# Attention's AV products on TensorE: from split 16-bit halves to plain fp32 in column tiles

## The chip, the cores and the metric

The kernel runs on the eight cores of one Trainium2 chip. The metric is the device time of one launch in microseconds, taken from the slowest core. The batch of 32 sequences is shared out, four to a core; every core also works through sequence 0, because a routing decision in the second layer depends on it. The cores do not talk to each other.

## The reference

The input `x` is 32 x 256 x 256 (batch, sequence, feature) in fp32, with a context of the same shape and a mask. Two layers follow each other. Three attentions of 16 heads of 16 features each are computed for a sequence:

- layer 0, self attention with the mask: `p = softmax(q k^T / 4 + (1 - mask) * -1e9)`, `o = p v`, then an output product, a gated context term, a layer norm and a feed-forward part with 1024 hidden features;
- layer 1, causal block-sparse self attention: `p = softmax(where(allowed and causal, q k^T / 16, ...))`, `o = p v`; which 64-wide blocks are allowed is decided by a small router on sequence 0;
- layer 1, cross attention to the context: `p = softmax(q k^T / 4)`, `o = p v`, an output product, a layer norm and a second feed-forward part.

```python
p = jax.nn.softmax(scores, axis=-1)
out = jnp.einsum('bhqk,bhkd->bhqd', p, vh)
```

All of it is fp32, and the kernel keeps about fp32 accuracy. The change touches the second of the two lines above, `p v`, in all three attentions.

## The kernel before

A core works through 13 attentions, in the order of the list `ATTENTIONS`: (0, b) is the first attention of sequence b of this core (b = 0 to 4), (1, b) and (2, b) are the second and third (b = 1 to 4). Each has 16 heads, so there are 208 heads, numbered j. Time is counted in slots. In slot s every engine takes its step of head s minus a fixed lag, and between these steps the pieces that a schedule puts into the slot (layer norms, transposes, q/k/v products, output products, feed-forward parts). Each engine's program is written out in that order; engines wait for each other by semaphores only, and an engine that waits holds up all that stands behind it in its queue.

The steps of head j, before:

- slot j, TensorE `scores` (L875 to L889): two matmuls into `SC[j % 2]`; VectorE `minimum` (L642 to L663) adds the mask and finds the row minimum (the scores are negated).
- slot j+1, ScalarE `exps` (L530 to L541): two exponentials into `PR`, a ring of three.
- slot j+2, TensorE `turn` (L891 to L900): the 128x128 blocks of the probabilities are transposed into the PSUM tile `PT[j % 2]`, four blocks of a head, three in the causal attention, whose fourth is zero.
- slot j+3, ScalarE `high` (L521 to L528) copies `PT` into fp16, `PH`; VectorE `low_half` (L675 to L680) then writes the remainder `PT - PH`, `PL`, and releases `PT`.
- slot j+4, TensorE `products` (L902 to L917): for each block one matmul with the block of `PH` stationary and one with that of `PL`; the moving operand is V, in which three bf16 parts of each head's 16 features and one column of ones stand side by side, 49 columns. The ones give the row sum of the softmax.
- slot j+5, after every fourth head: VectorE `sums` (L665 to L673) takes the reciprocals and adds the three parts; GpSimd `outputs` (L482 to L495) multiplies into `o_tok`.

The V operand is made by piece `v`: ScalarE writes the high part (L570), VectorE the rest (L728), GpSimd the middle and low parts (L472, L474). `AV` is one PSUM bank that is not doubled: the first head of a group of four waits until the sums of the group before were read.

On TensorE a slot runs as scores, pieces, turn, products. Its other work, in the helper `three` (L853 to L858), are products in three fp32r passes over 256 columns each. The only plain fp32 products are those of the start-up (L836 to L842), and the router's.

## Time and profile before

| what | value |
|---|---|
| time, median of 3 runs | 563.39 us (563.16 to 565.35) |
| profiled execution: span of its slowest core, core 5 | 566.4 us (all cores 557.0 to 566.4) |
| TensorE matmul busy | 457.3 us (81%) |
| VectorE busy | 440.2 us (78%) |
| ScalarE busy | 386.9 us (68%) |
| GpSimd busy | 199.2 us (35%) |
| first scores of head 0 / first scores of the last attention | 46.0 us / 487.3 us from the start |

The span runs from the first to the last instruction of a core in one profiled execution; no other time is given for that execution, and its span lies 3.0 us above the median of the timed runs. Busy time is a union of instructions. For TensorE the end of a matmul is modelled and holds its way through the array, so a busy TensorE need not be a full one; how close matmuls follow each other is read from their starts in the timeline. A row of the windows view has the stretch (us from the span's start), its length, then the busy time and the instructions of TensorE's matmuls, TensorE's weight loads, VectorE, ScalarE and GpSimd, and at its end the mean granted clock of TensorE (1.00 is 2.4 GHz), the share of the DMA engines and GB/s. A row of a group of instructions has line, engine, operation, output and inputs, shapes and count, then busy us, mean ns, and the engine's idle time before them with what ended it.

### The profile page before, as it was taken

The numbers are of one execution on the slowest core, as the hardware profiler recorded it, in microseconds if no ns is written. First come the engines' busy times: TensorE is split into PE (matmuls) and PEld (weight loads), VectorE is DVE, ScalarE is ACT, GpSimd is POOL, SyncE is SP. The second block draws the span as 40 slices with busy tenths as digits, with TensorE's granted clock in tenths as the row PEclk, the third lists the DMA queues.
The fourth block names the chain that finished last, engine by engine and source line by source line (L and its number), as shares of the span: only waits on it lengthen the run. The fifth ranks groups of instructions, "written<-read, shape, count | busy, mean of one in ns | idle before, by whom it ended". The sixth has DMA issues, their size and how long they took to land.

```text
span 566.4 us, 13278 instructions; the slowest of 8 cores (557.0 to 566.4 us)
## 1 busy us (share of the span) xinstructions
PE 457.3 (81%) x4598; PEld 422.4 (75%) x4598; DVE 440.2 (78%) x1319; ACT 386.9 (68%) x888; POOL 199.2 (35%) x251
## 2 busy tenths in 40 slices
PE   3837878799789979979978778887789787988756
PEld 3737857689788978978878677776689686877746
DVE  2755999978889988988878999899876989587220
ACT  2344787778658768768668788688787877877312
POOL 2340242443344444424435323232434333312313
PEclk9965678979979979989989998899899989998959
DMA  7596832320230220220210413030402303000000
GB/s 191 126 185 153 144 97 65 86 67 20 57 94 20 57 75 2 58 74 2 66 49 2 105 32 100 16 104 24 113 20 65 87 25 89 2 21 1 19 1 19
DMA packets 56001, 35.88 MB, mean 63 GB/s; under 512 B 6016, under 2 KB 52096, under 8 KB 55936
## 3 DMA queue, kind: packets, MB, share of 16 engines
q1 hardware_dynamic: 51760, 27.44, 19.7%
q10 hardware_dynamic: 4176, 7.60, 5.7%
q8 instruction: 37, 0.61, 0.5%
q14 instruction: 28, 0.23, 0.1%
HBM read 13.53 MB, written 1.05 MB: 26 GB/s over the span
## 4 chain that ended last, share of the span: by engine, by line
PE 47%; DVE 27%; ACT 10%; issue 9%; DMA 4%; POOL 3%; POOLq 0%; DVEq 0%; ACTq 0%; SPq 0%; PEldq 0%
PE T L856 9%; PE PT L898 9%; PE T L858 8%; PE T L857 8%; DVE PL L679 6%; PE SC L887 4%; DVE xhat L706 4%; DVE PR L659 4%; PE AV L914 3%; PE T L938 3%; ACT hf L581 3%; DVE bn L690 3%; ACT PR L540 2%; DVE nmax L653 2%; PE T L836 2%
## 5 line engine op out<-in xcount | busy, mean ns | idle before, releaser
L527 ACT ACTIVATE PH<-PT 128x512 f16<-128x512 f32 (+1 forms) x208 | 117.1, 563 | 48.3 <-PE PT L898 47.1
L898 PE MATMUL PT<-ident,PR 128*128 128x128 f32 x768 | 131.6, 295 | 18.2 <-DVE PL L679 15.3
L679 DVE TENSOR_TENSOR PL<-PT,PH 128x512 f16<-128x512 f32 (+1 forms) x208 | 133.6, 642 | 14.6 <-ACT PH L527 14.5
L540 ACT ACTIVATE PR<-PR,nmax 128x256 f32<-128x256 f32 (+1 forms) x288 | 123.1, 479 | 6.6 <-DVE nmax L659 5.8
L898 PEld LDWEIGHTS PT<-ident,PR 128*128 128x128 f32 x768 | 96.3, 152 | 29.6 <-issue 25.8
L887 PE MATMUL SC<-KS,QS 96*128 96x256 bf16 (+1 forms) x416 | 82.4, 282 | 5.1 <-ACT PR L540 4.8
L856 PE MATMUL T<-XH,WH 128*128 128x256 f32 x232 | 77.1, 332 | 3.4 <-DVE XL L712 1.7
L914 PE MATMUL AV<-V,PH 128*128 128x49 bf16 x768 | 71.6, 191 | 7.3 <-DVE osum L672 7.1
L479 POOL TENSOR_TENSOR hl<-hf,hh 128x512 fp32r<-128x512 f32 x36 | 46.3, 1285 | 78.7 <-ACT hh L587 78.7
L857 PE MATMUL T<-XL,WH 128*128 128x256 f32 x232 | 70.3, 303 | 0.0
L914 PE MATMUL AV<-V,PL 128*128 128x49 bf16 x768 | 70.0, 188 | 0.0
L858 PE MATMUL T<-XH,WL 128*128 128x256 f32 x232 | 69.9, 301 | 0.0
L659 DVE CUSTOM_DVE_ANT_0 PR<-SC,mask_add 128x256 f32<-128x256 f32 x160 | 60.6, 415 | 10.6 <-PE SC L887 10.5
L914 PEld LDWEIGHTS AV<-V,PH 128*128 128x128 f16 x768 | 61.1, 100 | 10.2 <-DVE osum L672 10.1
L463 POOL CAST parts<-rest 128x512 bf16<-128x512 f32 x26 | 16.8, 646 | 113.3 <-DVE rest L736 113.3
L914 PEld LDWEIGHTS AV<-V,PL 128*128 128x128 f16 x768 | 53.0, 101 | 3.7
L856 PEld LDWEIGHTS T<-XH,WH 128*128 128x128 f32 x232 | 49.7, 214 | 7.6 <-ACT hf L581 3.5
L540 ACT ACTIVATE PR<-SC,nmax 128x256 f32<-128x256 f32 x128 | 54.2, 484 | 1.4 <-DVE nmax L653 1.4
L938 PE MATMUL T<-ident,xhat 128*128 128x128 f32 x92 | 17.9, 326 | 42.4 <-DVE xhat L706 41.1
L552 ACT ACTIVATE XH<-T 128x512 fp32r<-128x512 f32 x36 | 21.4, 595 | 44.3 <-PE T L938 44.3
L653 DVE TENSOR_REDUCE nmax<-SC 128x2 f32<-128x512 f32 x64 | 43.6, 682 | 9.4 <-PE SC L887 8.8
L857 PEld LDWEIGHTS T<-XL,WH 128*128 128x128 f32 x232 | 49.6, 214 | 0.0
(127 smaller groups left out, 1103.5 us busy)
## 6 DMA issues: line engine op xcount, KB each, us to landing
QS<-parts SPq DMA_DIRECT2D x156, 64.0 KB, 2.8
KS<-parts SPq DMA_DIRECT2D x156, 64.0 KB, 2.7
X<-weights ACTq DMA_DIRECT2D x18, 256.0 KB, 6.7
ctx_tok<-ctx_in SPq DMA_DIRECT2D x9, 256.0 KB, 3.1
hf<-weights ACTq DMA_DIRECT2D x6, 256.0 KB, 6.0
X<-x SPq DMA_DIRECT2D x5, 256.0 KB, 3.7
mask_add<-mask SPq DMA_DIRECT2D x5, 256.0 KB, 2.9
stage<-weights ACTq DMA_DIRECT2D x5, 256.0 KB, 6.3
```

Source lines behind the costliest of these rows:

```text
L479: pool.tensor_tensor(hl[n % 2][:, :, :], hf[:, :, :], hh[n % 2][:, :, :], ALU.subtract).then_inc(sem("h_low"), 1)
L527: act.activation(PH[j % RING_T][:, blocks(a), :], PT[j % 2][:, blocks(a), :], ACT.Copy).then_inc(sem("p_high"), 1)
L540: ins = act.activation(probs, scored, ACT.Exp, bias=nmax[:, j % RING_P, qt:qt + 1], scale=-1.0)
L653: dve.tensor_reduce(nmax[:, j % RING_P, :], SC[j % 2][:, :, :], axis=AX.X, op=ALU.min).then_inc(sem("min_done"), 1)
L659: ins = dve.tensor_tensor_reduce(out=PR[:, j % RING_P, qt, 0:n], in0=SC[j % 2][:, qt, 0:n], in1=added[:, qt, 0:n], scale=1.0, scalar=3.4e3 ...
L679: dve.tensor_tensor(PL[j % RING_T][:, at, :], PT[j % 2][:, at, :], PH[j % RING_T][:, at, :], ALU.subtract).then_inc(sem("p_low"), 1)
L856: pe.matmul(out, sh, mh, start=first, stop=False, skip_group_check=not lone)
L857: pe.matmul(out, sh, ml, start=False, stop=False, skip_group_check=not lone)
L858: return pe.matmul(out, sl, mh, start=False, stop=last, skip_group_check=not lone)
L887: ins = pe.matmul(SC[j % 2][:, qt, 0:n], QS[r][:, h8, qt * P:(qt + 1) * P], KS[r][:, h8, 0:n], start=True, stop=True)
L898: ins = pe.transpose(PT[j % 2][:, block_of(kc, qt), :], PR[:, j % RING_P, qt, kc * P:(kc + 1) * P], ident[:, :])
L914: ins = pe.matmul(AV[:, qt * GROUP + h % GROUP, :], half[j % RING_T][:, block_of(kc, qt), :], V[g % 2][:, kc, h, :], start=(kc == 0 and ha ...
```

## The change

V is kept in fp32, one part of 16 features and the column of ones: 17 columns. It becomes the stationary operand, and the turned probabilities, copied once in fp32 to `PK`, the moving one, up to 256 query columns at a time. The output is then turned: features on partitions, queries on columns. Heads i of a group of four write to partitions 32*(i % 4), that is, to four different column tiles of the array. `products` works on two heads at once, in every second slot, alternating the heads for each half of the keys: four matmuls for a pair. In the causal attention the second half of the keys needs only 128 of the query columns.

The copy to `PK` is on ScalarE for three heads of four and on VectorE for the fourth; `PH`, `PL` and their two steps go. After a group of four, VectorE copies the PSUM sums to SBUF (`lift`, slot j+5), TensorE transposes them back with two 128x128 transposes (`lay_back`, end of slot j+5), and VectorE takes the reciprocals and multiplies into `o_tok` (`outputs`, slot j+6); GpSimd no longer takes part. The ring of turned probabilities grows from three to four. The three-way split of V goes. VectorE zeroes `AV` once at the start.

```diff
-VC = 3 * HD + 1
+VC = HD + 1
+COLS = 2 * HD
...
-EXP_LAG, TURN_LAG, SPLIT_LAG, AV_LAG, OUT_LAG = 1, 2, 3, 4, 5
-RING_P, RING_T = 3, 3
-GROUP = 4
+EXP_LAG, TURN_LAG, COPY_LAG, AV_LAG, LIFT_LAG, OUT_LAG = 1, 2, 3, 4, 5, 6
+RING_P, RING_T = 3, 4
+GROUP, PAIR = 4, 2
+COPY_BY_VECTOR = 4
...
-TENSOR_ORDER = ["scores", "pieces", "turn", "products"]
+TENSOR_ORDER = ["scores", "pieces", "turn", "products", "lay_back"]
...
-        V = [sb(f"V{n}", [P, TT, H, VC], BF16) for n in range(2)]
+        V = [sb(f"V{n}", [P, TT, H, VC]) for n in range(2)]
...
-        PH = [sb(f"PH{n}", [P, KC * TT, P], FP16) for n in range(RING_T)]
-        PL = [sb(f"PL{n}", [P, KC * TT, P], FP16) for n in range(RING_T)]
-        osum = sb("osum", [P, TT * GROUP, HD])
+        PK = [sb(f"PK{n}", [P, KC * TT, P]) for n in range(RING_T)]
+        lifted = sb("lifted", [P, S])
...
-        AV = ps("AV", [P, TT * GROUP, VC])
+        AV = ps("AV", [P, 2, S])
...
-        def block_of(kc, qt):
-
-            return qt if kc == 0 else KC * TT - 1 - qt
+        def block_of(a, kc, qt):
+
+            return TT * kc + qt - (a == 1 and kc == 1)
 
         def blocks(a):
             return slice(0, KC * TT - (a == 1))
+
+        def by_vector(j):
+            return j % COPY_BY_VECTOR == COPY_BY_VECTOR - 1
+
+        def copied(j):
+
+            own = sum(by_vector(i) == by_vector(j) for i in range(j + 1))
+            return sem("copied_by_vector" if by_vector(j) else "copied_by_scalar"), own
...
-                elif name == "v":
-                    g = AT[int(k[5]), b]
-                    v = V[g % 2]
-                    pool.wait_ge(*freed(name, k, b))
-                    by_head = rest[BUILT.index((name, k, b)) % 2][:, :, :].rearrange("p t (h f) -> p t h f", f=HD)
-                    pool.tensor_copy(v[:, :, :, HD:2 * HD], by_head).then_inc(sem("v_mid"), 1)
-                    pool.wait_ge(sem("v_mid"), g + 1)
-                    pool.tensor_tensor(v[:, :, :, 2 * HD:3 * HD], by_head, v[:, :, :, HD:2 * HD],
-                                       ALU.subtract).then_inc(sem("v_low"), 1)
                 elif name in ("up0", "up1", "up2", "up3"):
                     n = HIDDEN.index((name, k, b))
                     pool.wait_ge(sem("h_high"), n + 1)
                     pool.tensor_tensor(hl[n % 2][:, :, :], hf[:, :, :], hh[n % 2][:, :, :],
                                        ALU.subtract).then_inc(sem("h_low"), 1)
 
-            def outputs(j):
-                if j % GROUP == GROUP - 1:
-                    a, b = attention(j)
-                    g = j % H // GROUP
-                    pool.wait_ge(sem("o_sum"), j // GROUP + 1)
-
-                    if g == 0 and j >= H:
-                        pa, pb = attention(j - H)
-                        pool.wait_ge(*product("tro", ("ffn0", "mid", "ffn1")[pa], pb))
-                    pool.tensor_tensor(
-                        o_tok[:, :, g * GROUP * HD:(g + 1) * GROUP * HD].rearrange("p t (h f) -> p t h f", f=HD),
-                        osum[:, :, :].rearrange("p (t h) f -> p t h f", h=GROUP),
-                        orec[:, :].rearrange("p (t h) -> p t h", h=GROUP).unsqueeze(3).to_broadcast([P, TT, GROUP, HD]),
-                        ALU.mult).then_inc(sem("o_ready"), 1)
-
-            stream([(outputs, OUT_LAG)], [], piece)
+            stream([], [], piece)
...
-            def high(j):
-
+            def copy_turned(j):
+
+                if by_vector(j):
+                    return
                 a = attention(j)[0]
                 act.wait_ge(sem("turned"), j + 1)
                 if j >= RING_T:
-                    act.wait_ge(sem("av_done"), j - RING_T + 1)
-                act.activation(PH[j % RING_T][:, blocks(a), :], PT[j % 2][:, blocks(a), :],
-                               ACT.Copy).then_inc(sem("p_high"), 1)
+                    act.wait_ge(sem("pair_done"), (j - RING_T) // PAIR + 1)
+                act.activation(PK[j % RING_T][:, blocks(a), :], PT[j % 2][:, blocks(a), :],
+                               ACT.Copy).then_inc(copied(j)[0], 1)
...
-            def sums(j):
+            def lift(j):
 
                 if j % GROUP == GROUP - 1:
-                    dve.wait_ge(sem("av_done"), j + 1)
+                    dve.wait_ge(sem("pair_done"), (j + 1) // PAIR)
+                    if j >= GROUP:
+                        dve.wait_ge(sem("laid_back"), j // GROUP)
+                    dve.tensor_copy(lifted[:, :], AV[:, 0, :]).then_inc(sem("lift_done"), 1)
+
+            def outputs(j):
+
+                if j % GROUP == GROUP - 1:
+                    g, q = j // H, j % H // GROUP
+                    dve.wait_ge(sem("laid_back"), j // GROUP + 1)
                     if j >= GROUP:
                         dve.wait_ge(sem("o_ready"), j // GROUP)
-                    dve.reciprocal(orec[:, :], AV[:, :, 3 * HD])
-                    dve.tensor_reduce(osum[:, :, :], AV[:, :, 0:3 * HD].rearrange("p g (r f) -> p g f r", r=3),
-                                      axis=AX.X, op=ALU.add).then_inc(sem("o_sum"), 1)
-
-            def low_half(j):
+                    laid = AV[:, 1, :].rearrange("p (t h f) -> p t h f", t=TT, h=GROUP)
+                    rec = orec[:, :].rearrange("p (t h) -> p t h", h=GROUP)
+                    dve.reciprocal(rec, laid[:, :, :, HD]).then_inc(sem("reciprocal_done"), 1)
+
+                    if q == 0 and g:
+                        pa, pb = ATTENTIONS[g - 1]
+                        dve.wait_ge(*product("tro", ("ffn0", "mid", "ffn1")[pa], pb))
+                    dve.wait_ge(sem("reciprocal_done"), j // GROUP + 1)
+                    dve.tensor_tensor(
+                        o_tok[:, :, q * GROUP * HD:(q + 1) * GROUP * HD].rearrange("p t (h f) -> p t h f", f=HD),
+                        laid[:, :, :, 0:HD], rec.unsqueeze(3).to_broadcast([P, TT, GROUP, HD]),
+                        ALU.mult).then_inc(sem("o_ready"), 1)
+
+            def copy_turned(j):
+                if not by_vector(j):
+                    return
                 a = attention(j)[0]
-                dve.wait_ge(sem("p_high"), j + 1)
-                at = blocks(a)
-                dve.tensor_tensor(PL[j % RING_T][:, at, :], PT[j % 2][:, at, :], PH[j % RING_T][:, at, :],
-                                  ALU.subtract).then_inc(sem("p_low"), 1)
+                dve.wait_ge(sem("turned"), j + 1)
+                if j >= RING_T:
+                    dve.wait_ge(sem("pair_done"), (j - RING_T) // PAIR + 1)
+                dve.tensor_copy(PK[j % RING_T][:, blocks(a), :], PT[j % 2][:, blocks(a), :]).then_inc(copied(j)[0], 1)
...
-            stream([(sums, OUT_LAG), (minimum, 0), (low_half, SPLIT_LAG)], [], piece)
+            stream([(outputs, OUT_LAG), (lift, LIFT_LAG), (minimum, 0), (copy_turned, COPY_LAG)], [], piece)
...
-                    pe.wait_ge(sem("p_low"), j - 1)
+                    pe.wait_ge(*copied(j - 2))
                 for qt in range(TT):
                     for kc in range(1 if a == 1 and qt == 0 else KC):
-                        ins = pe.transpose(PT[j % 2][:, block_of(kc, qt), :],
+                        ins = pe.transpose(PT[j % 2][:, block_of(a, kc, qt), :],
                                            PR[:, j % RING_P, qt, kc * P:(kc + 1) * P], ident[:, :])
                 ins.then_inc(sem("turned"), 1)
 
             def products(j):
+
+                if j % PAIR != PAIR - 1:
+                    return
                 a = attention(j)[0]
-                g, h = j // H, j % H
-                if h == 0:
-                    pe.wait_ge(sem("v_low"), g + 1)
-                if j % GROUP == 0 and j:
-                    pe.wait_ge(sem("o_sum"), j // GROUP)
-                pe.wait_ge(sem("p_low"), j + 1)
-                for qt in range(TT):
-                    nk = 1 if a == 1 and qt == 0 else KC
-                    for kc in range(nk):
-                        for half in (PH, PL):
-                            ins = pe.matmul(AV[:, qt * GROUP + h % GROUP, :], half[j % RING_T][:, block_of(kc, qt), :],
-                                            V[g % 2][:, kc, h, :], start=(kc == 0 and half is PH),
-                                            stop=(kc == nk - 1 and half is PL))
-                ins.then_inc(sem("av_done"), 1)
+                g = j // H
+                if j % H == PAIR - 1:
+                    pe.wait_ge(*freed("v", f"build{a}", attention(j)[1]))
+                if j % GROUP == PAIR - 1 and j >= GROUP:
+                    pe.wait_ge(sem("o_ready"), j // GROUP)
+                pe.wait_ge(*copied(j - 1))
+                pe.wait_ge(*copied(j))
+                for kc in range(KC):
+                    q0 = P if a == 1 and kc == 1 else 0
+                    first = block_of(a, kc, q0 // P)
+                    for i in (j - 1, j):
+                        at = COLS * (i % GROUP)
+                        turned = PK[i % RING_T][:, first:first + (S - q0) // P, :].rearrange("p b q -> p (b q)")
+                        ins = pe.matmul(AV[at:at + VC, 0, q0:S], V[g % 2][:, kc, i % H, :], turned,
+                                        start=(kc == 0), stop=(kc == KC - 1))
+                ins.then_inc(sem("pair_done"), 1)
+
+            def lay_back(j):
+
+                if j % GROUP == GROUP - 1:
+                    pe.wait_ge(sem("lift_done"), j // GROUP + 1)
+                    for qt in range(TT):
+                        ins = pe.transpose(AV[:, 1, qt * P:(qt + 1) * P], lifted[:, qt * P:(qt + 1) * P], ident[:, :])
+                    ins.then_inc(sem("laid_back"), 1)
...
-            steps = dict(scores=(scores, 0), turn=(turn, TURN_LAG), products=(products, AV_LAG))
+            pe.wait_ge(sem("av_zeroed"), 1)
+            steps = dict(scores=(scores, 0), turn=(turn, TURN_LAG), products=(products, AV_LAG),
+                         lay_back=(lay_back, LIFT_LAG))
```

## Rows read from the trace of the kernel before

**Rows 1.** Page, part 1: busy time of each engine, share of the span, instructions.
```profile
PE 457.3 (81%) x4598; PEld 422.4 (75%) x4598; DVE 440.2 (78%) x1319; ACT 386.9 (68%) x888; POOL 199.2 (35%) x251
```

**Rows 2.** Page, part 4: the chain that ended last, by engine.
```profile
PE 47%; DVE 27%; ACT 10%; issue 9%; DMA 4%; POOL 3%; POOLq 0%; DVEq 0%; ACTq 0%; SPq 0%; PEldq 0%
```

**Rows 3.** Windows, columns as said above: attentions all, (0, 0), (1, 3), (2, 2), tail.
```profile
46.00:522.80 476.80, 403.83 (x4265) 372.97 (x4265) 407.49 (x1240) 358.21 (x831) 172.29 (x215) 0.92 0.23 58
...
46.00:89.30 43.30, 36.19 (x282) 31.90 (x283) 37.74 (x123) 31.01 (x70) 10.65 (x12) 0.66 0.55 125
328.70:355.40 26.70, 21.65 (x237) 18.74 (x234) 24.89 (x104) 21.97 (x56) 8.87 (x14) 0.87 0.24 63
...
416.10:451.30 35.20, 32.05 (x363) 29.95 (x360) 27.53 (x56) 28.46 (x68) 15.02 (x17) 1.00 0.23 61
...
522.80:566.40 43.60, 29.66 (x225) 27.44 (x221) 9.01 (x19) 12.89 (x27) 12.56 (x13) 0.80 0.04 12
```

**Rows 4.** Who waited for whom: total us, times, longest; TensorE waits in the slots.
```profile
PE T L938 <- DVE xhat L706: 41.1, 22, 3.7
PE PT L898 <- DVE PL L679: 15.3, 28, 1.4
PE AV L914 <- DVE osum L672: 7.1, 7, 1.6
```

**Rows 5.** Timeline of TensorE, one head of attention (0, 1): start, us, instruction.
```profile
100.33 0.63 PE L898 MATMUL PT<-ident,PR 128*128 128x128 f32 x4 [0.65 <-DVE PL L679]
100.80 0.19 PE L914 MATMUL AV<-V,PH 128*128 128x49 bf16 x1
100.83 0.18 PE L914 MATMUL AV<-V,PL 128*128 128x49 bf16 x1
...
100.98 0.18 PE L914 MATMUL AV<-V,PL 128*128 128x49 bf16 x1
101.00 0.38 PE L887 MATMUL SC<-KS,QS 96*128 96x256 bf16 x2
```

**Rows 6.** Groups by form: TensorE's AV products and the turns.
```profile
L914 PE MATMUL AV<-V,PH 128*128 128x49 bf16 x768 | 71.6, 191 | 7.3 <-DVE osum L672 7.1
L914 PE MATMUL AV<-V,PL 128*128 128x49 bf16 x768 | 70.0, 188 | 0.0
```

**Rows 7.** Timeline of TensorE, plain fp32 at the low clock, then at the high.
```profile
18.37 1.91 PE L841 MATMUL T<-X,o_tok 128*128 128x256 f32 x4
...
23.19 1.10 PE L841 MATMUL T<-hf,o_tok 128*128 128x256 f32 x4 [0.19 <-DVE o_tok L628]
```

**Rows 8.** Line 841, all records: duration in ns, min/median/max.
```profile
L841 PE MATMUL T<-X,o_tok x8: 379/541/634, 18.4 to 27.8; 128*128 128x256 f32 x8
L841 PE MATMUL T<-hf,o_tok x4: 379/379/454, 23.2 to 23.9; 128*128 128x256 f32 x4
```

**Rows 9.** Groups by form: what leaves VectorE, ScalarE and GpSimd.
```profile
L679 DVE TENSOR_TENSOR PL<-PT,PH 128x512 f16<-128x512 f32 x144 | 98.3, 683 | 12.2 <-ACT PH L527 12.1
L527 ACT ACTIVATE PH<-PT 128x512 f16<-128x512 f32 x144 | 85.9, 597 | 36.2 <-PE PT L898 35.5
...
L679 DVE TENSOR_TENSOR PL<-PT,PH 128x384 f16<-128x384 f32 x64 | 35.3, 552 | 2.4 <-ACT PH L527 2.4
L527 ACT ACTIVATE PH<-PT 128x384 f16<-128x384 f32 x64 | 31.2, 488 | 12.1 <-PE PT L898 11.6
...
L672 DVE TENSOR_REDUCE osum<-AV 128x128 f32<-128x384 f32 x52 | 26.2, 504 | 0.0
...
L728 DVE TENSOR_TENSOR rest<-T,V 128x512 f32<-128x512 f32 x13 | 8.9, 687 | 2.6 <-ACT V L570 2.3
```

**Rows 10.** Groups by form: nearest rows for what comes.
```profile
L552 ACT ACTIVATE XH<-T 128x512 fp32r<-128x512 f32 x36 | 21.4, 595 | 44.3 <-PE T L938 44.3
...
L736 DVE SCALAR_TENSOR_TENSOR rest<-T,bcol,parts 128x256 f32<-128x256 f32 x52 | 22.7, 479 | 19.5 <-ACT parts L561 19.0
...
L659 DVE CUSTOM_DVE_ANT_0 PR<-SC,sparse 128x128 f32<-128x128 f32 x64 | 17.9, 279 | 4.1 <-PE SC L887 3.9
...
L671 DVE RECIPROCAL orec<-AV 128x8 f32<-128x8 f32 x52 | 10.2, 197 | 1.7 <-PE AV L914 1.7
...
L790 DVE COPY X<-keep 128x256 f32<-128x256 f32 x1 | 0.3, 294 | 0.0
```

More of the change, by code:

```diff
@@ L193 @@
 HIDDEN = order(lambda n: n.startswith("up"))
-BUILT = order(lambda n: n in ("qk0", "v", "qk1"))
+BUILT = order(lambda n: n in ("qk0", "qk1"))
 CONTEXTS = order(lambda n: n == "trc")
@@ L594, in _ @@
                 load_unit(n)
-            stream([(high, SPLIT_LAG), (exps, EXP_LAG)], [], piece)
+            stream([(copy_turned, COPY_LAG), (exps, EXP_LAG)], [], piece)
         @block.vector
@@ L720, in piece @@
                         old, old_k, old_b = BUILT[i - 2]
[L721 to L737 removed]
+                        dve.wait_ge(sem("qk_low"), 2 * AT[int(old_k[5]), old_b] + int(old[2]) + 1)
+                    c = int(name[2])
+                    dve.wait_ge(sem("qk_high"), 2 * g + c + 1)
+                    for n, w in enumerate("qk"):
+                        at = BCOL[f"{w}{k[5]}"] + c
+                        ins = dve.scalar_tensor_tensor(left[:, n, :], bank(name, k)[:, n, :], bcol[:, at:at + 1],
+                                                       parts[c][:, 0, n, :], ALU.add, ALU.subtract)
                     ins.then_inc(sem("bank2_freed"), 1)
```

26 lines of the change are left out of this document (5 added, 21 removed).

## The prediction

> **What bounds the kernel now.** I read the engines' busy times first, then the windows by attention, then the chain and the waits. No engine is full: TensorE 81%, VectorE 78%, ScalarE 68% [rows 1]. Over the 13 attentions, 476.8 us, TensorE is busy 403.8, VectorE 407.5, ScalarE 358.2 [rows 3]; so TensorE loses 73 us in waits, 5.6 per attention. The chain is TensorE in 47% and VectorE in 27% [rows 2]. The largest TensorE waits in the slots are for VectorE: 41.1 us for the normalized rows, 15.3 for `PL`, 7.1 for the sums [rows 4]. The kernel is bound by both engines and by the waits between them. Where TensorE was the heavier one, attention (2, 2), it was busy 32.05 of 35.2 us with VectorE at 27.5: 3.15 us of waits are left [rows 3].
>
> **AV on TensorE, what goes.** The groups say 71.6 + 70.0 = 141.6 us busy [rows 6], 0.68 us a head; that is not its price. In the timeline eight AV matmuls start from 100.80 to 100.98 and the next scores at 101.00: 0.20 us a head, 25.5 ns from start to start, though each record is 183 ns long [rows 5]. The remaining 158 ns are way through the array, beside the next one. So what leaves is 0.41 us a pair of heads (16 matmuls), and 12 x 25.5 ns = 0.31 in the causal attention.
>
> **AV on TensorE, what comes.** The trace has plain fp32 products of 256 columns, in the start-up. Six such products leave 8 + 4 = 12 records [rows 8]: an fp32 product is two. Four records take 1.10 us at the high clock, the last being 379 ns long [rows 7, 8]: (1.10 - 0.379) / 3 = 0.24 from start to start, the first of them being longer (454). A record less the way through the array gives 379 - 158 = 0.22. At the low clock (1.91 - 0.634) / 3 = 0.425, half of which is 0.213. I take 0.216, and 0.108 for 128 columns. A pair has four products, eight records:
> - none beside another: 8 x 0.216 = 1.73 us (causal 4 x 0.216 + 4 x 0.108 = 1.30);
> - the two heads wholly beside each other: 0.86 (0.65);
> - in order: A1 | A2 with B1 | B2 with A1' | A2' with B1' | B2', where A and B are the heads and 1 and 2 the records of a product. Records of one head can't overlap (same tile), and starts are in order in every row here. That is five steps: 1.08 us (causal 3 x 0.216 + 2 x 0.108 = 0.86).
> No row shows two column tiles at work, so the first two are the bounds; I take the third, which lies between. More per pair: 1.08 - 0.41 = 0.67 for the 9 x 8 = 72 pairs of the attentions of kinds 0 and 2, 0.56 for the 4 x 8 = 32 causal ones: 48 + 18 = 66 us. `lay_back` adds 104 transposes; four turns take 0.63 us with the last some 0.27 [rows 5], 0.11 each: 11 us. Together +77 (bounds +55 and +138).
>
> The rows show AV matmuls following turns and scores following AV with no gap, as all of them use the whole array [rows 5]. The Trainium skill, in TensorEngine Tiling (Array Packing), Key Properties, says that changing the tiling mode drains TensorE; that speaks against this change, which goes into column tiles and out once per pair. No run shows yet whether it holds.
>
> What a switch could cost is bounded by the way through the array, 0.158 us, and by 0; two per pair are 0 to 33 us. I take half, +17.
>
> The same skill, in TensorE: Matmul & The Clock Gate, Part 3, says that matmuls on different column tiles run side by side, in strict order, and gives 2.38 times for three tiles. An estimate from that page: at the same share, 79%, two heads would take 1.73 / 1.59 = 1.09 us, where my step count gives 1.08.
>
> **VectorE, ScalarE, GpSimd.** VectorE loses `PL`, 98.3 + 35.3 = 133.6, the three-part sum, 26.2, and V's rest, 8.9 [rows 9]. It gains 52 copies of 128x512 out of PSUM: 52 x 0.59 (two of 0.294) = 31, at most 52 x 0.69 = 36; 52 lifts of 128x256, 0.294 to 0.479, say 20; 52 multiplies of 128x128, 0.279, 15; the reciprocals stay [rows 9, 10]. Net -103 us, 8 per attention. ScalarE copied 208 heads in 85.9 + 31.2 = 117 us; the fp32 copy has the same duration (0.595 against 0.597), and it has three in four left: -29 [rows 9, 10]. GpSimd only loses work; it was at 35% [rows 1]. None of this counts directly. What it buys is TensorE's waits. The 73 us should fall: VectorE goes to some 305 of 477, the copy of a head no longer passes through two engines, and `PL` is gone as a releaser. If each attention kept the 3.15 us of (2, 2), 41 would remain; VectorE is freer than it was there, so I take 31 (bounds 20 and 50): -42 (-53 and -23).
>
> **Added waits.** `lay_back` stands last in slot j+5 and waits for `lift`, which is near the front of VectorE's slot j+5. `outputs` waits for `lay_back` at the front of VectorE's slot j+6; behind it stand the minimum, and by it the exponential and the turn two slots later, so there is room while VectorE's work in a slot (some 305 / 208 = 1.5 us) is less than TensorE's (2.3). `products` of the next pair wait for `outputs` at the end of slot j+6, after scores, pieces and turn. I cost these at 0. If that cover were gone, a group would pay lift, reciprocal and multiply, 0.35 + 0.2 + 0.28, 52 times: 43 us; it lies inside the range. Zeroing `AV` hides behind the loads at the start. The last head's output comes one slot later: +1.
>
> **Clock.** TensorE's mean granted clock in the attentions is 0.92, in (0, 0) 0.66 [rows 3]: 16% of 477 us, 76 us, passed at 1.2 GHz instead of 2.4. In (0, 0) TensorE was busy 84% of the time, in (2, 2), at 1.00, 91% [rows 3]. With longer TensorE work and fewer waits some of it should go: -8 (bounds: -20, if most of it goes; +13, if it all stays and 16% of the added 77 runs at half speed).
>
> **Sum.** +77 + 17 - 42 - 8 + 1 = +45. From the profiled execution, 566.4, that is 611; its slowest core lies 3 us above the median of the runs, 563.4, so I predict **609 us**. With the bounds of switch, waits and clock this case has its own range, 575 to 645.
>
> **Rivals.**
> - *The heads don't overlap at all* (the two column tiles run one after another; the change doesn't do what it says). For: records of whole-array fp32 products never do. +138 in place of +77, waits down to 22 since TensorE is near full: +138 + 17 - 51 - 8 + 1 = +97: 660 us.
> - *The heads overlap wholly, TensorE stays the bound*: +55 + 8 - 42 - 8 + 1 = +14, 577 us. For: short stationary loads, 17 columns. Against: the order of the records.
> - *Relief wins, faster*: the place is TensorE's wait for VectorE's normalized rows and `PL`. The heads overlap wholly, switches cost nothing, and the waits fall from 73 to 10: 55 - 63 - 8 + 1 = -15, 548 us. With +55, and the clock's -8, it decides from 73 - 55 + 8 = 26 us of remaining waits, 2.0 per attention. For: VectorE is full in some stretches, 24.9 of 26.7 us in attention (1, 3) [rows 3], and it loses 103 us. Against: (2, 2) kept 3.15 with a VectorE at 78%, from the layer norm's own chain of VectorE, GpSimd, VectorE, which the change leaves as it is.
>
> **How the numbers follow.** Forecast 0.47; no overlap 0.17; full overlap with TensorE the bound 0.18; relief wins 0.18. No change within 0.5% (2.8 us, about what a measurement of this kernel can tell from none) only comes at the border of the last two: 0.04, half from each. That gives faster 0.16, same 0.04, slower 0.80. The range, 552 to 655, leaves out half of the relief case and half of the no-overlap case; the likeliest case's own is 575 to 645.
>
> **What would show it.** In the profile after: AV with 832 records, two per product, of 379 ns for 256 columns; starts of one head's two records 0.216 apart, and the second head's first record right behind the first head's second. If all are 0.216 apart, the first rival holds. A gap of some 0.16 us before the first AV record after a turn, and before what follows, shows the switch. VectorE's busy time near 337, ScalarE's near 358, TensorE's waits near 31 us in the attentions, with the clock there at 0.94 or more. The prediction is wrong if the records are shorter than 379 ns, as a narrow stationary operand might allow, if TensorE's waits stay near 73 because they come from the layer norms' chain, or if the clock falls with 17 columns in use.

## The result, and the profile after

The changed kernel takes 585.56 us (median of 4 runs, 583.46 to 588.43) where the kernel before takes 564.37 us in the same comparison: 1.0369 of it, 95% interval 1.0322 to 1.0416. It is 21 us slower. 609 us and +45 us were forecast. In some executions the cores of one half of the chip show a lower granted clock and take some per cent longer; times and ratios from here on are of the executions without that.

Page, part 1 and the chain of part 4, of the changed kernel (compare [rows 1, 2]):

```profile
PE 507.9 (87%) x3998; PEld 405.9 (69%) x3998; DVE 358.0 (61%) x1203; ACT 365.7 (62%) x836; POOL 155.2 (26%) x173
...
PE 67%; DVE 12%; issue 8%; ACT 6%; DMA 6%; POOL 1%; POOLq 0%; DVEq 0%; ACTq 0%; SPq 0%; PEldq 0%
```

VectorE fell by 82 us (103 were forecast), ScalarE by 21 (29 forecast), GpSimd by 44; TensorE rose by 51 and now makes up 67% of the chain instead of 47%. The windows, all 13 attentions first, then (0, 0), (2, 2) and the tail, are read beside [rows 3]:

```profile
47.10:541.40 494.30, 450.57 (x3673) 354.35 (x3675) 327.61 (x1124) 338.03 (x781) 131.80 (x141) 0.97 0.22 56
...
47.10:91.10 44.00, 37.20 (x237) 27.84 (x237) 33.10 (x116) 29.71 (x68) 8.10 (x8) 0.75 0.54 130
...
431.70:469.60 37.90, 36.97 (x312) 29.99 (x310) 22.50 (x48) 27.39 (x65) 11.68 (x12) 1.00 0.22 57
...
541.40:586.60 45.20, 32.10 (x213) 27.69 (x212) 7.74 (x18) 12.05 (x25) 11.58 (x11) 0.81 0.04 12
```

The attentions take 494.3 us instead of 476.8. TensorE's busy time there went from 403.8 to 450.6 (+46.8), its waits from 73.0 to 43.7 (-29.3), its clock from 0.92 to 0.97. The start before them is 1.1 us longer, the tail 1.6. In (2, 2) only 0.9 us of waits are left of 37.9, where the prediction had taken the old 3.15 as a floor.

The timeline of TensorE, one ordinary pair of heads and one causal pair (start, us; the AV group's duration runs to the end of its last record):

```profile
201.42 0.60 PE L896 MATMUL PT<-ident,PR 128*128 128x128 f32 x4
201.95 1.04 PE L918 MATMUL AV<-PK,V 128*17 128x256 f32 x8
202.93 0.39 PE L885 MATMUL SC<-KS,QS 96*128 96x256 bf16 x2
...
305.06 0.49 PE L896 MATMUL PT<-ident,PR 128*128 128x128 f32 x3
305.48 0.83 PE L918 MATMUL AV<-PK,V 128*17 128x256 f32 x8
306.25 0.34 PE L885 MATMUL SC<-KS,QS 96*128 96x128 bf16 x2
```

Eight records of 379 ns lie in 1.04 us, so the last starts 0.66 us after the first: three steps of 0.22. The eight records take four steps, two by two. The four turns need 4 x 0.108 = 0.43 us but the first AV record starts 0.53 after the first turn: 0.10 is lost. From the first AV record to the next scores 0.98 us pass, 4 x 0.216 = 0.86 and another 0.11. A pair costs 0.10 + 0.98 = 1.08 us; a causal pair 0.10 + 0.77 = 0.87.

Groups by form of the changed kernel:

```profile
L896 PE MATMUL PT<-ident,PR 128*128 128x128 f32 x768 | 122.4, 279 | 8.4 <-DVE PK L687 5.5 <-PE T L856 2.2 <-ACT PR L527 0.5
L918 PE MATMUL AV<-PK,V 128*17 128x256 f32 x704 | 97.7, 392 | 12.2 <-DVE o_tok L675 11.4 <-issue 0.4
...
L687 DVE COPY PK<-PT 128x512 f32<-128x512 f32 x36 | 24.6, 684 | 1.3 <-PE PT L896 1.3
...
L658 DVE COPY lifted<-AV 128x256 f32<-128x256 f32 x52 | 21.8, 420 | 23.2 <-PE AV L918 23.0
```

Its waits on TensorE, beside [rows 4]:

```profile
PE T L949 <- DVE xhat L713: 22.5, 17, 3.7
PE AV L918 <- DVE o_tok L675: 11.4, 13, 2.4
```

The wait for the normalized rows fell from 41.1 to 22.5 us, that for `PL` is gone (the copies on VectorE take 5.5), and the wait of AV for the bank rose from 7.1 to 11.4 [rows 4]. The 768 turns are the same instructions as in the kernel before, where they were busy longer:

```profile
L898 PE MATMUL PT<-ident,PR 128*128 128x128 f32 x768 | 131.6, 295 | 18.2 <-DVE PL L679 15.3 <-PE T L858 2.1
```

122.4 us for 131.6: most of that is the clock. At 2.4 GHz the turns start 108 ns apart, at 1.2 GHz 213 ns. Two views of the stretches of the attentions at 1.2 GHz alone, 14 of them before and 5 after, show how much TensorE work fell into them (first their length in us, then the busy time of each engine):

```profile
sum 80.80, PE 73.60 PEld 66.91 DVE 71.07 ACT 53.50 POOL 14.74; mean PE 5.26 PEld 4.78 DVE 5.08 ACT 3.82 POOL 1.05
...
sum 31.90, PE 28.37 PEld 20.76 DVE 21.96 ACT 17.81 POOL 5.70; mean PE 5.67 PEld 4.15 DVE 4.39 ACT 3.56 POOL 1.14
```

TensorE was busy 73.6 us at the low clock before and 28.4 after. At the high clock that work takes about half, so the clock cost 37 us before and costs 14 now: it gave back some 23 us on these two cores, an estimate from these rows (20 us by the medians of all eight cores).

### The profile page after: what moved, and what is told of

Its sections match the earlier page's. It is cut to its first block, busy times and chain, and to the rows that moved or that the text cites. A ratio compares the mean times of both kernels' runs of the same rounds, so it can differ in the third digit from the quotient of the medians.

```text
span 586.6 us, 11933 instructions; the slowest of 8 cores (577.5 to 586.6 us)
## 1 busy us (share of the span) xinstructions
PE 507.9 (87%) x3998; PEld 405.9 (69%) x3998; DVE 358.0 (61%) x1203; ACT 365.7 (62%) x836; POOL 155.2 (26%) x173
## 3 DMA queue, kind: packets, MB, share of 16 engines
HBM read 13.53 MB, written 1.05 MB: 25 GB/s over the span
## 4 chain that ended last, share of the span: by engine, by line
PE 67%; DVE 12%; issue 8%; ACT 6%; DMA 6%; POOL 1%; POOLq 0%; DVEq 0%; ACTq 0%; SPq 0%; PEldq 0%
PE AV L918 13%; PE PT L896 10%; PE T L854 10%; PE T L856 10%; PE T L855 10%; PE SC L885 7%; DMA X<-weights 3%; PE T L949 3%; DVE xhat L713 2%; PE T L834 2%; DVE bn L697 2%; ACT PR L527 1%; PE AV L927 1%; DVE PR L646 1%; ACT hf L568 1%
## 5 line engine op out<-in xcount | busy, mean ns | idle before, releaser
L896 PE MATMUL PT<-ident,PR 128*128 128x128 f32 x768 | 122.4, 279 | 8.4 <-DVE PK L687 5.5
L514 ACT ACTIVATE PK<-PT 128x512 f32<-128x512 f32 (+1 forms) x156 | 88.0, 564 | 55.4 <-PE PT L896 54.6
L918 PE MATMUL AV<-PK,V 128*17 128x256 f32 (+1 forms) x832 | 104.9, 374 | 12.2 <-DVE o_tok L675 11.4
L896 PEld LDWEIGHTS PT<-ident,PR 128*128 128x128 f32 x768 | 92.3, 145 | 13.0 <-issue 10.9
L885 PE MATMUL SC<-KS,QS 96*128 96x256 bf16 (+1 forms) x416 | 79.3, 273 | 1.2 <-ACT PR L527 1.1
L854 PE MATMUL T<-XH,WH 128*128 128x256 f32 x232 | 73.5, 317 | 2.8 <-DVE XL L719 1.5
L646 DVE CUSTOM_DVE_ANT_0 PR<-SC,mask_add 128x256 f32<-128x256 f32 x160 | 60.9, 418 | 22.8 <-PE SC L885 22.5
L918 PEld LDWEIGHTS AV<-PK,V 128*17 128x17 f32 x832 | 35.0, 98 | 56.0 <-DVE o_tok L675 16.7
L885 PEld LDWEIGHTS SC<-KS,QS 96*128 96x128 bf16 x416 | 33.3, 100 | 40.2 <-issue 27.8
L640 DVE TENSOR_REDUCE nmax<-SC 128x2 f32<-128x512 f32 x64 | 43.8, 685 | 20.5 <-PE SC L885 20.3
L568 ACT ACTIVATE hf<-T,bcol 128x256 f32<-128x256 f32 x72 | 30.2, 470 | 35.8 <-PE T L856 33.1
L646 DVE CUSTOM_DVE_ANT_0 PR<-SC,sparse 128x128 f32<-128x128 f32 (+1 forms) x128 | 40.1, 351 | 13.1 <-PE SC L885 12.8
L855 PEld LDWEIGHTS T<-XL,WH 128*128 128x128 f32 x232 | 46.5, 200 | 0.0
L856 PEld LDWEIGHTS T<-XH,WL 128*128 128x128 f32 x232 | 46.3, 200 | 0.0
```

Of the source, the lines that this page charges most:

```text
L514: act.activation(PK[j % RING_T][:, blocks(a), :], PT[j % 2][:, blocks(a), :], ACT.Copy).then_inc(copied(j)[0], 1)
L568: ins = act.activation(hf[:, j, :], bank(name, k)[:, j, :], ACT.Relu, bias=bcol[:, at:at + 1])
L640: dve.tensor_reduce(nmax[:, j % RING_P, :], SC[j % 2][:, :, :], axis=AX.X, op=ALU.min).then_inc(sem("min_done"), 1)
L646: ins = dve.tensor_tensor_reduce(out=PR[:, j % RING_P, qt, 0:n], in0=SC[j % 2][:, qt, 0:n], in1=added[:, qt, 0:n], scale=1.0, scalar=3.4e3 ...
L854: pe.matmul(out, sh, mh, start=first, stop=False, skip_group_check=not lone)
L855: pe.matmul(out, sh, ml, start=False, stop=False, skip_group_check=not lone)
```

## Experiments

Each run is compared with the kernel before on the same chip, whose median lay between 564.9 and 566.7; ratios are to it.

The start, up to the first scores, takes 39 to 49 us, and differs by several us between the cores of one execution; the slowest core is often one with a long start, so windows of single cores are good to a few us only.

**The order of the products.** Edit of the changed kernel:

```diff
-                for kc in range(KC):
-                    for i in (j - 1, j):
+                for i in (j - 1, j):
+                    for kc in range(KC):
```

> The changed kernel with the four products of a pair in another order: both key halves of the first head, then both of the second; the same eight records, the same two column tiles. In the changed kernel the trace shows the two heads' records 6 ns apart and the next step 216 ns later, four steps a pair. Theory 1 (overlap comes from the order in the instruction stream, which alternates the heads; starts are strictly in order): only one or two of the eight records find the other tile free, seven or six steps instead of four, 0.43 to 0.65 us more a pair in 72 pairs and somewhat less in 32: +40 to +60 us, 625 to 645 us. Theory 2 (each column tile works through its own records, whatever the other tile's are): four steps as before, 586 us, starts still in twos.

Measured 585.9 us, ratio 1.0354 (1.0312 to 1.0396), the same as the changed kernel. The timeline of TensorE:

```profile
202.34 0.60 PE L896 MATMUL PT<-ident,PR 128*128 128x128 f32 x4
202.87 1.05 PE L918 MATMUL AV<-PK,V 128*17 128x256 f32 x8
203.85 0.39 PE L885 MATMUL SC<-KS,QS 96*128 96x256 bf16 x2
```

Again eight records in 1.05 us, although four records of one head now stand in the stream before the first of the other. Theory 2 holds: a column tile works through its own records, and a record of the other tile does not wait behind them. (The trace does not name the tile of a record. That the records side by side are those of different heads, and not the two of one product, follows from the next run: there 16 records of eight products take four steps, where two records of one product side by side would still make eight.) My five steps rested on starts in the order of the stream, and that is what fell.

**Four heads together.** Edit of the changed kernel:

```diff
-RING_P, RING_T = 3, 4
-GROUP, PAIR = 4, 2
+RING_P, RING_T = 3, 5
+GROUP, PAIR = 4, 4
...
-                    for i in (j - 1, j):
+                    for i in range(j - PAIR + 1, j + 1):
...
-        stage = [hf, X[4], X[3], X[2], sb("stage0", [P, KC, S])]
+        stage = [hf, X[4], X[3], X[2], ctx_tok]
```

> The changed kernel with four heads together instead of two, once in four slots, in all four column tiles; the ring of turned probabilities goes from four to five, and to make room in SBUF the last weight staging buffer shares the context's buffer and the router's small tiles move. Theory 1 (the price of AV is steps of 216 ns plus two switches of some 95 ns per burst, and TensorE's work sets the time): 16 records in four steps, 0.865 + 0.19 = 1.06 us for four heads where the changed kernel takes twice that: -1.06 us x 36 - 0.86 x 16 = -52 us of TensorE's work; VectorE and ScalarE then hold it up a little more, so about 540 to 550 us, faster than the kernel before. Theory 2 (no more than two tiles go side by side): eight steps, only the switches are saved, 10 us: 575 us. Theory 3 (the waits added by lifting and laying back set the time): 580 to 586.

(The excerpt leaves out how the router's small tiles move.) Measured 556.62 us, ratio 0.9829 (0.9802 to 0.9857): 1.7% faster than the kernel before. Timeline of TensorE, one burst:

```profile
209.79 0.60 PE L901 MATMUL PT<-ident,PR 128*128 128x128 f32 x4
210.32 1.06 PE L923 MATMUL AV<-PK,V 128*17 128x256 f32 x16
211.31 0.39 PE L890 MATMUL SC<-KS,QS 96*128 96x256 bf16 x2
```

The window of its attentions, columns as in [rows 3]:

```profile
42.60:512.10 469.50, 413.94 (x3663) 346.12 (x3663) 329.54 (x1124) 337.63 (x780) 131.71 (x142) 0.94 0.25 59
```

Sixteen records take the time that eight took: 0.99 us to the next scores where a pair took 0.98. Theory 1's mechanism holds, theories 2 and 3 fall. The time missed its band by 7 us: TensorE's busy time fell by 36.6 us against the changed kernel, not 52, with the clock back from 0.97 to 0.94, and its waits rose from 43.7 to 55.6. What a shorter TensorE program saves is partly paid back in both. The wait for the normalized rows is back at 35.3 us, from 22.5 in the changed kernel:

```profile
PE T L954 <- DVE xhat L716: 35.3, 19, 3.7
```

**No column tiles.** Edit of the changed kernel:

```diff
-                        ins = pe.matmul(AV[at:at + VC, 0, q0:S], V[g % 2][:, kc, i % H, :], turned,
-                                        start=(kc == 0), stop=(kc == KC - 1))
+                        wide = V[g % 2][:, kc, :, :].rearrange("p h f -> p (h f)")[:, VC * (i % GROUP):VC * (i % GROUP) + P]
+                        ins = pe.matmul(AV[:, 0, q0:S], wide, turned, start=(kc == 0 and i == j - 1),
+                                        stop=(kc == KC - 1 and i == j))
```

> The changed kernel with the same moving operand and the same number of products, but a stationary operand of 128 columns (V of several heads) and the output over all 128 partitions: no column tiles, so no switch and no overlap. All products of a pair are added up in one place, so the output is not the reference's. Theory 1 (steps plus switches): eight steps of 216 ns in a row, 1.73 us a pair instead of 0.865 + 0.19 = 1.06: +0.67 x 72 + 0.44 x 32 = +62 us, no gap before the first record: 640 to 648 us. Theory 2 (the price of the change lies in the added waits of lift, lay back and the outputs, not in TensorE's work): under 600.

Measured 636.02 us, ratio 1.123 (1.1201 to 1.1258). Timeline of TensorE:

```profile
199.86 0.60 PE L896 MATMUL PT<-ident,PR 128*128 128x128 f32 x4
200.29 1.89 PE L918 MATMUL AV<-PK,V 128*128 128x256 f32 x8
202.02 0.38 PE L885 MATMUL SC<-KS,QS 96*128 96x256 bf16 x2
```

The window of its attentions, columns as in [rows 3]:

```profile
45.70:589.40 543.70, 511.07 (x3672) 464.50 (x3673) 329.53 (x1124) 338.84 (x781) 131.36 (x141) 0.98 0.20 51
```

The first AV record starts 0.43 us after the first turn and the scores 1.73 = 8 x 0.216 after the first AV record: no gap on either side, so the two gaps of the changed kernel belong to the column tiles. Busy time rose by 60.5 us, as theory 1 said; the time by 50, because TensorE's waits shrank by another 11 (32.6 left), and it came out 4 us under theory 1's band. The wait for the normalized rows, 22.5 us in the changed kernel, shrank most:

```profile
PE T L949 <- DVE xhat L713: 16.5, 15, 3.7
```

**Twice the switches.** Edit of the changed kernel:

```diff
-TENSOR_ORDER = ["scores", "pieces", "turn", "products", "lay_back"]
+TENSOR_ORDER = ["scores", "pieces", "front", "turn", "products", "lay_back"]
...
-                for kc in range(KC):
+                if True:
```

> The changed kernel with the products of a pair split around the turn: first key half before the four transposes, second key half after them. The same records and the same steps (two and two), but twice as many passages from the whole array to column tiles and back. Theory 1 (each passage costs some 95 ns in and 95 ns out, seen as 202 ns where 108 are usual and 312 where 216 are usual): +0.19 us x 104 = +20 us, 602 to 606 us. Theory 2 (the gaps are waits for the copies or semaphores and would pass elsewhere): 584 to 588.

(`front` issues the products of the first key half, kc = 0, `products` those of the second.) Measured 611.67 us, ratio 1.0787 (1.0745 to 1.0829), 26 us above the changed kernel's 585.56. The window of the attentions:

```profile
45.50:565.40 519.90, 470.87 (x3671) 341.68 (x3671) 327.30 (x1124) 339.44 (x781) 131.81 (x141) 0.98 0.23 53
```

Timeline of TensorE, the first half of a pair and the turns behind it:

```profile
205.00 0.61 PE L921 MATMUL AV<-PK,V 128*17 128x256 f32 x4
205.55 0.66 PE L896 MATMUL PT<-ident,PR 128*128 128x128 f32 x4
```

Busy time rose by 20.3 us, the 104 x 0.19 of theory 1: four records need 2 x 0.216 = 0.43 us and the turns follow after 0.55. The waits grew by 5.3, since the first half of a pair now asks for the `AV` bank earlier (20.9 us of that wait, 11.4 in the changed kernel); with them the time is 6 us above theory 1's band.

```profile
PE AV L921 <- DVE o_tok L675: 20.9, 23, 2.8
```

The switch costs about 0.1 us each way, nearly what the prediction took as its half (17 us; 104 x 0.19 = 20).

**Relief alone.** Edit of the kernel before:

```diff
-            stream([(sums, OUT_LAG), (minimum, 0), (low_half, SPLIT_LAG)], [], piece)
+            stream([(sums, OUT_LAG), (minimum, 0)], [], piece)
...
-                        for half in (PH, PL):
+                        for n, half in enumerate((PH, PH)):
...
-                pe.wait_ge(sem("p_low"), j + 1)
+                pe.wait_ge(sem("p_high"), j + 1)
```

> The kernel before with VectorE's PL step left out; TensorE still issues the same eight AV matmuls a head, all with PH, so the low half of the probabilities is missing from the output. VectorE loses 133.6 us of work and the copy of a head passes through one engine, as in the change; TensorE's work is unchanged. Theory 1 (about half of TensorE's 73 us of waits come from VectorE's load): -25 to -40 us, 526 to 541, TensorE's waits in the attentions 35 to 45 us, its clock at 0.93 or 0.94. Theory 2 (the waits come from the layer norms' chain, and what closed 29 us of them in the changed kernel was TensorE's own longer work): -10 us or less, 556 to 566.

Measured 544.22 us, ratio 0.9625 (0.9548 to 0.9701). It lies between the theories: -21 us. The window of the attentions:

```profile
46.10:504.10 458.00, 391.89 (x4268) 366.76 (x4268) 298.59 (x1035) 354.70 (x831) 172.59 (x215) 0.94 0.25 60
```

Its waits, three rows (total us, times, longest):

```profile
PE T L938 <- DVE xhat L706: 39.3, 18, 6.0
PE SC L887 <- ACT PR L540: 8.3, 20, 1.4
...
PE PT L898 <- ACT PR L540: 3.0, 13, 0.4
```

109 us off VectorE in the attentions took only 7 us from TensorE's waits (66.1 left) and 12 from its busy time, with the clock at 0.94. This core is the one that waits longest: on the eight cores, from first to last scores, the waits are 60.4 to 66.1 us, median 63, where the kernel before has 70.0 to 75.1, median 73, so relief took some 10. The wait for the normalized rows, 41.1 before, stayed at 39.3. The 15.3 us of waits for `PL` are gone, but others took part of their place, those for ScalarE's exponentials above all. The 12 us are the clock: TensorE was busy 51.2 us at 1.2 GHz instead of 73.6, which is worth 11. The step of the prediction by which relief of VectorE closes the waits is refuted as to the greater part: 7 to 10 us where it had 42.

**TensorE work alone.** Edit of the kernel before:

```diff
-                for qt in range(TT):
+                for again in range(3 * TT):
+                    qt = again % TT
```

> The kernel before with each head's AV matmuls issued three times over (24 of 49 columns instead of 8, the last round counts; the output is the same). That is 16 x 25.5 ns = 0.41 us more a head, 0.31 in the causal attention, 79 us in all, next to the 76 us that the change adds; VectorE and ScalarE keep their load. Theory 1 (denser TensorE work by itself lifts the clock and fills part of the waits): clock 0.96 or more, +79 - 25 (clock) - 15 (waits) = +39, about 603 us. Theory 2 (clock and waits improved in the changed kernel only because VectorE was relieved): clock near 0.92, +65 to +79 us, 630 to 645.

Measured 588.6 us, ratio 1.0382 (1.0315 to 1.0449). The window of the attentions:

```profile
44.20:544.00 499.80, 455.30 (x7258) 435.60 (x7259) 407.44 (x1240) 360.78 (x832) 173.24 (x215) 0.96 0.22 56
```

The same row of its waits:

```profile
PE T L939 <- DVE xhat L706: 32.9, 19, 3.7
```

79 us of matmuls added 51.5 us of busy time, with the clock from 0.92 to 0.96, and took 28.5 us off the waits (44.5 left), though VectorE was as loaded as ever. Theory 1 holds in kind; it gave the waits 13 us too little. Of the 27.5 us by which busy time grew less than the work, the clock explains some 16 (40.9 us of work at 1.2 GHz instead of 73.6); the other 11 I can't place. The numbers are almost those of the changed kernel (busy 450.6, waits 43.7, clock 0.97).

**Both.** The two edits together:

> Both of the last two edits of the kernel before at once: VectorE's PL step left out (the low half of the probabilities is missing from the output), and each head's AV matmuls issued three times over. So it has the changed kernel's two effects, 134 us less on VectorE and 79 us more on TensorE, without column tiles, lifting or laying back. The two alone gave 546 us (TensorE waits 66 of 73 us left) and 589 us (45 left). Theory 1 (TensorE's longer work fills the waits by itself, and relief of VectorE adds a few us on top, as in the changed kernel, where giving VectorE its load back cost 12 us): 575 to 586 us, waits 38 to 44. Theory 2 (the two gains add up, each closes its own waits): 589 - 19 = 570 us or less, waits under 37. Theory 3 (the new structure, not work and relief, explains the changed kernel's time): 560 or less.

Measured 573.84 us, ratio 1.0115 (1.0076 to 1.0155). The window of the attentions:

```profile
39.60:525.80 486.20, 446.48 (x7259) 430.66 (x7260) 298.86 (x1035) 358.02 (x832) 174.12 (x217) 0.97 0.24 58
```

39.7 us of waits are left on this core, the most of the eight; on the others 34.5 to 38.6. Over the work alone, relief brings 1.0382 to 1.0115, 15 us; over the kernel before, 1 to 0.9625, it brought 21. The two effects nearly add up in the time; theory 1's band is missed by 1 us and theory 2's by 4; the waits of the core shown lie in theory 1's band, those of six of the eight cores in theory 2's. The run does not tell the two apart. Theory 3 falls. The changed kernel, at 1.0369, lies 2.5% above this one, 14 us, with about the same TensorE work but less relief: its VectorE is busy 327.6 us in the attentions, here 298.9.

**VectorE's load given back.** Edit of the changed kernel:

```diff
-COPY_BY_VECTOR = 4
+COPY_BY_VECTOR = 1
```

> The changed kernel with all copies of the turned probabilities on VectorE instead of one in four: VectorE gets 156 x 0.6 = 93 us back, so that it is about as loaded as in the kernel before (450 us), and ScalarE loses 88. TensorE's work is unchanged. Theory 1 (VectorE's load is worth TensorE's waits): the waits rise from 44 by 15 to 30 us, 600 to 616 us. Theory 2 (with its longer work TensorE alone sets the time): 584 to 590.

Measured 598.05 us, ratio 1.0551 (1.0477 to 1.0626), 1.8% or 10 us above the changed kernel. The window of the attentions:

```profile
43.30:551.20 507.90, 459.07 (x3671) 357.92 (x3671) 406.14 (x1278) 270.63 (x628) 132.16 (x142) 0.96 0.22 55
```

The waits rose by 5 us (48.8), the busy time by 8.5. Both bands are missed, by 2 and by 8 us; the relief of VectorE, here and between the runs *TensorE work alone* and *Both*, is worth 10 to 15 us where TensorE is the longer program, and 5 us of it show as waits. At 10 us for 78.5 us of load, the 29 us more on VectorE in the changed kernel than in the run of both edits are worth some 4 of its 14 us, an estimate from these two runs.

**Bursts alone.** Edit of the kernel before (with the ring of four and the room in SBUF):

```diff
+            def products(j):
+                if j % 2:
+                    one_head(j - 1)
+                    one_head(j)
```

> The kernel before with the AV products of two heads issued together in every second slot, as the changed kernel does, and nothing else of it: the same matmuls, the ring of turned probabilities four instead of three, and the same room made in SBUF as in the kernel with four heads together. It asks where the 12 us come from that the changed kernel takes over the kernel before with only the two effects of work and relief (586 against 574). Theory 1 (the bursts: TensorE's slots of unequal length make the others wait): 570 to 577 us. Theory 2 (not the bursts, but the chain of lift, lay back and outputs): 562 to 568 us.

Measured 570.31 us, ratio 1.0107 (1.0057 to 1.0158). Theory 1: issuing two heads in every second slot costs 6 us (3 to 9) with the same matmuls. In the profiled executions the stretch from first to last scores is 3 us longer by the median of the eight cores, 476 for 473. If bursts cost as much in the changed kernel, 8 of the 14 us are left, some 4 of them for VectorE's load; the rest lies in the new structure, lift, lay back and the later outputs, where AV waits 4.3 us longer for its bank. No run takes these apart.

**Three versions of the four-head kernel**, each one edit: every second copy on VectorE (`COPY_BY_VECTOR = 2`), none on VectorE, and the AV burst ahead of the pieces (`TENSOR_ORDER = ["scores", "products", "pieces", "turn", "lay_back"]`).

> The kernel with four heads together, with every second copy on VectorE instead of every fourth: +31 us on VectorE (330 to 361 in the attentions), -29 on ScalarE (338 to 309). Theory 1 (ScalarE is the next bound behind TensorE, its copies wait for the ring of five that only a finished burst frees): 548 to 553 us. Theory 2 (TensorE's waits are for VectorE's layer norm rows, 35 us): 558 to 566. In between: neither is the bound.

> The kernel with four heads together, with no copy of the turned probabilities on VectorE (one in four before, one in two in the run that was 5.6 us slower): -31 us on VectorE, +29 on ScalarE. Theory 1 (VectorE's place in the queue ahead of the layer norm's rows is what TensorE waits for, 35 us there): 549 to 554 us. Theory 2 (ScalarE, whose copies already wait 34 us for a burst to free the ring of five, becomes the bound at some 367 of 470 us): 558 to 565 us.

> The kernel with four heads together, with the burst of AV products moved ahead of the pieces and the turn in its slot. It frees the ring of turned probabilities up to a slot's work earlier, for which ScalarE's copies waited 34 us. Theory 1 (that wait delays the exponentials behind it on ScalarE and so TensorE): 548 to 554 us. Theory 2 (ScalarE's wait is slack; now the burst waits for the last copy, which VectorE makes at the end of the slot before): 556 to 565 us.

Measured 562.19 us (ratio 0.9938, 0.9909 to 0.9967), 555.33 us (0.9776, 0.9730 to 0.9823) and 576.05 us (1.0187, 1.0114 to 1.0260). Load on VectorE hurts, and ScalarE is not the next bound: theory 2 of the first, the direction of theory 1 of the second, though its interval overlaps that of the four-head kernel (0.9802 to 0.9857), so the last step, 1.3 us, is not told from none. The early burst is a miss of both theories: by the ratios it is 20 us slower. Window of the attentions of that run:

```profile
40.80:529.00 488.20, 423.24 (x3671) 355.80 (x3672) 328.41 (x1125) 339.02 (x780) 131.05 (x141) 0.93 0.21 57
```

Its waits on TensorE:

```profile
PE AV L923 <- DVE PK L690: 12.5, 14, 2.1
PE AV L932 <- DVE lifted L661: 6.4, 6, 1.4
```

TensorE waits 65.0 us instead of 55.6, of which 12.5 are the burst's wait for the last copy, as theory 2 named it, and it is busy 9 us longer. Some 7 of these 9 are the clock: TensorE was busy 61.2 us at 1.2 GHz instead of 46.5. That is this core's alone, the other seven have 38 to 51; the longer waits are there on every core, 65.0 to 69.6 us.

## Why the prediction was wrong, step by step

The direction, the place and the sort of cost were right; the size was 45 us for 21. In the two profiled executions, 566.4 and 586.6 us, the terms are:

| term | forecast | measured |
|---|---|---|
| AV records and laying back | +77 | +57 |
| switches | +17 | +20 |
| TensorE's waits | -42 | -29 |
| clock | -8 | -23 |
| not placed | | -7 |
| start and tail | +1 | +3 |
| sum | +45 | +20 (the rounded terms give +21) |

The first two measured terms together are (1.08 - 0.41) x 72 + (0.87 - 0.31) x 32 = 66 us and 11 for laying back, 77, of which 104 x 0.19 = 20 are switches. Busy time grew by only 46.8 us. Of the 30 between, the clock is 23, half of the 45 us by which TensorE's work at 1.2 GHz shrank; the other 7 are not placed. Waits shorter than the 158 ns that a record holds as its way through the array don't show as waits but as busy time, and some may have gone; no run tests that.

1. *What AV cost before*: right. Start to start, not the 141.6 us of the groups, is the price; with those the change would have looked like a gain.
2. *An fp32 product is two records of 379 ns, 0.216 apart*: right, from twelve records of the start-up.
3. *Five steps a pair*: wrong, four. The failed step is "starts are in order in every row here": every row before used one tile only. Head by head, the same four steps came out. This is the term of 20 us (77 forecast, 57 measured), and the full overlap was named as a bound. The strict order and the estimate of 1.09 us for two heads, which the prediction took from the Trainium skill, TensorE: Matmul & The Clock Gate, Part 3, stood on the same side; the runs show otherwise, four steps of 0.216, 0.86 us, in either order, and they decide.
4. *Switch, +17*: right in size, by luck as to the half: the bounds were 0 and 33, and nothing in the rows chose between them. It is 0.10 us on each side of a burst, absent without column tiles, doubled by splitting. By the Trainium skill, TensorEngine Tiling (Array Packing), Key Properties, a change of the tiling mode drains TensorE; the traces agree, with these 0.10 us in and out.
5. *Waits, -42, by VectorE's relief*: wrong in its cause and too large by 13. Relief alone took 7 to 10 us of waits, TensorE work alone 28.5. The more work TensorE has, the less it waits for the normalized rows: 41.1 us before, 32.9 with work alone, 22.5 in the changed kernel, 16.5 without column tiles. I read it so that a longer TensorE program arrives later at these waits and finds them done. The floor of 3.15 us taken from attention (2, 2) was none either; (2, 2) itself went to 0.9.
6. *Clock, -8, bounds -20 and +13*: mis-sized by 15 us, 23 for 8, past its own bound (20 by the median of all cores). The turns show it directly (131.6 to 122.4 us busy); with the scores (82.4 to 79.3) and the first three product groups (217.3 to 208.7) 21 us are seen on unchanged instructions. Work alone lifted the clock from 0.92 to 0.96 with nothing else changed. I had the share of low clock, 76 us, and gave the change too little of it: at half speed 76 us can be worth up to 38, so -20 was no bound for "most of it goes".
7. *Added waits at 0*: not quite; the wait for the AV bank rose by 4.3 us, and bursts in every second slot cost 6 in the kernel before, a cost that I had not named at all.
8. *The range of the likeliest case, 575 to 645*: its own bounds of switch, waits and clock add up to some 568 to 664, so it was drawn too narrow, though the time lies in it. The errors did not all go one way: overlap, clock and what is not placed made the forecast 42 us too high, waits, switch and start 18 too low.

The rival of full overlap with TensorE the bound, 577 us, came nearest in its mechanism, yet missed by 9 us: it had the waits and the clock of the forecast and half the price of the switches. Its nearness is in part luck, as its errors in the waits and in the clock went against each other. No overlap, 660, is what taking the tiles away approaches (636). The relief that wins did not come.

## What to carry to other kernels

Price TensorE work by the distance of starts, and expect part of it back where the engine waits and its clock sags: here the first 77 to 79 us of added matmuls cost some 22 us, but the next 62, on top of them, cost 50, as little was left to win; and the 52 us of work taken off by four heads a burst gave 29. With column tiles use all four at once: a burst of four heads took as long as one of two, and that, with a longer ring of copies, turned +3.7% into -1.7%. Before relieving an engine for the sake of another's waits, leave its work out once and see whether they close.

## What was not expected of the hardware

- Records for different column tiles do not keep the order of the instruction stream: four records of one head in front did not hold up the other head's first; the eight starts still came in four twos, 13 to 15 ns apart (202.871 and 202.884 us, then 203.098 and 203.112).
- Four column tiles with fp32 operands ran side by side at no visible loss: 16 records in four steps, 0.99 us to the next scores against 0.98 with eight.
- Going into or out of column tiles took about 0.1 us each way, less than the 0.158 us of way through the array.
- The granted clock did not fall with 17 stationary columns: 0.97 over the attentions, where the same products with 128 columns had 0.98 and the kernel before 0.92.
